# Decoder layer in split fp32: projection add moved behind the low parts, expert scaling and value splits on GpSimd, end of the memory stage reordered

## The edit

In short: in steps without a head pair VectorE adds the projection behind the low parts of `pT`; in steps 0 of a group the eight casts and low parts of Wo are spread over the step; in the last group GpSimd makes the low parts of the values and scales the experts' rows; in the lead the sums of a pair's blocks stand ahead of the low parts of Wo; at the end of the memory stage `add_memory(5)` stands behind the memory step 16, and the weights Wv are loaded and split earlier, from the other half of their buffer; the loads of bq and z are issued by ScalarE.

```diff
 # SyncE
             for m in range(MH):
-                if m == 5:
-                    sp.wait_ge(tr_done, tr("wqa", 3) + 1)
-                    sp.dma_start(bq_all, ...)
-                    sp.dma_start(z_all, ...)
+                if m == 6:
                     sp.wait_ge(tr_done, tr("mem", EARLY - 1) + 1)
                     sp.dma_start(mem[:, :, :], mem_heads[:, MH // 2:MH, :]).then_inc(mem_loaded, 16)
...
             sp.wait_ge(fold_done, MH)
+            load_wkv(0, 1)
             sp.dma_start(wo_raw, wo_rows[:, 0:GH, :]).then_inc(wo_loaded, 16)
...
             sp.wait_ge(rden_ready, 2 * NT)
-            for w in range(2):
-                load_wkv(w)
+            load_wkv(1, 0)
 # GpSimd
             for p in range(PAIRS):
                 form_sums(p)
-            for k in range(2 + NT, 2 + 2 * NT):
+
+            def v_low(g, t):
+                pool.wait_ge(v_hi, 8 * g + t + 1)
+                nc.gpsimd.tensor_tensor(v_ring[:, t % 2, :, 1, :], v_raw[:, t % 2, :, :],
+                                        v_ring[:, t % 2, :, 0, :].bitcast(F), ALU.subtract).then_inc(v_lo, 1)
+
+            def scale_expert(e):
+
+                if e >= 2:
+                    pool.wait_ge(out_written[e % 2], 16 * (e // 2))
+                pool.wait_ge(e_sum_ready, e + 1)
+                nc.gpsimd.tensor_tensor(e_out_of(e), e_xn_of(e), top[:, e % 2, 2, 2:3].broadcast_to([P, D]),
+                                        ALU.mult).then_inc(e_weighted, 1)
+                pool.wait_ge(e_weighted, e + 1)
+                nc.gpsimd.tensor_tensor(e_out_of(e), e_out_of(e), resid[:, e, :], ALU.add).then_inc(e_scaled, 1)
+
+            for t in range(1, NT):
+                if t >= 3:
+                    scale_expert(t - 3)
+                if t >= 2:
+                    root(NT + t)
+                if t < NT - 1:
+                    v_low(KV - 1, t + 1)
+            for k in range(2 * NT, 2 + 2 * NT):
                 root(k)
 # TensorE
-            for k in (6, 7):
-                pe.wait_ge(mm_act, mm_act_count(mm("klat", k)))
-            pe.wait_ge(sig_lo, 2 * NT)
+            pe.wait_ge(mm_act, mm_act_count(mm("klat", 6)))
             for p in range(LEAD + 1):
                 pair = (p, p % 2)
                 product_1(pair)
                 if p == 0:
+                    pe.wait_ge(mm_act, mm_act_count(mm("klat", 7)))
+                    pe.wait_ge(sig_lo, 2 * NT)
                     pe.wait_ge(t_lo, 2)
 # ScalarE
+                if i == 4:
+                    act.dma_start(bq_all, ...)
+                    act.dma_start(z_all, ...)
...
                 if t == 0 and not first_step:
                     act.wait_ge(wo_loaded, 16 * g + 16)
-                    for h in range(GH):
-                        if h < GH - 1:
-                            act.wait_ge(wo_used, (GH - 1) * (g - 1) + h + 1)
-                        else:
-                            act.wait_ge(proj_done, 8 * g)
+                    for h in range(4):
+                        act.wait_ge(wo_used, (GH - 1) * (g - 1) + h + 1)
                         wo_high(g, h)
...                     # behind the casts of pT and oT:
+                if t == 0 and not first_step:
+                    act.wait_ge(proj_done, 8 * g)
+                    for h in range(4, GH):
+                        wo_high(g, h)
 # VectorE, end of the memory stage (ScalarE's casts of Wv and Wk move in the same way)
             for i in range(2 * NT + 4):
                 if i < 2 * NT + 2:
                     memory_step(i)
-                else:
-                    wkv_low(i - 2 * NT - 2, wkv2, (i - 2 * NT) * KC)
+                if i == 2 * NT:
+                    add_memory(output_in(i - 1))
+                if i in (2 * NT, 2 * NT + 1):
+                    wkv_low(0, wkv2, 2 * KC, 1, (2 * (i % 2), 2 * (i % 2) + 1))
+                if i == 2 * NT + 2:
+                    wkv_low(1, wkv2, 3 * KC, 0)
                 if output_in(i):
                     x_low(tr("latent", output_in(i) - 1), output_in(i) - 1)
-                if output_in(i) is not None:
+                if output_in(i) is not None and i != 2 * NT - 1:
                     add_memory(output_in(i))
 # VectorE, lead
                 if p < LEAD:
                     sum_u3(p)
-                for h in range(2 * p, min(2 * p + 2, GH)):
-                    wo_low(0, h)
-                if p == LEAD - 1:
-                    v_low(0, 0)
-                if p < LEAD:
                     sum_21(p)
                     sum_22(p)
                     sum_u4(p)
+                    wo_low(0, 2 * p)
                     sum_12(p)
+                    wo_low(0, 2 * p + 1)
+                if p == LEAD - 1:
+                    v_low(0, 0)
 # VectorE, attention step
+            def add_projection(n, t):
+                dve.wait_ge(proj_done, n)
+                rows = resid[:, (t - 1) % NT, :]
+                nc.vector.tensor_tensor(rows, rows, bank[7][:, :], ALU.add).then_inc(proj_added, 1)
...
                     if t >= 4:
-                        scale_expert(t - 4)
+                        add_mix(t - 4)
                     expert_rows(t - 2)
...
-                if not (last_group and t == 7):
+                if not last_group:
                     v_low(g, t + 1)
-                if last_group and t >= 4:
-                    add_mix(t - 4)
-                if t == 0 and not first_step:
-                    for h in range(GH):
-                        wo_low(g, h)
...
-                if not first_step:
-                    dve.wait_ge(proj_done, n)
-                    rows = resid[:, (t - 1) % NT, :]
-                    nc.vector.tensor_tensor(rows, rows, bank[7][:, :], ALU.add).then_inc(proj_added, 1)
+                if t == 0 and p is not None and not first_step:
+                    for h in range(2):
+                        wo_low(g, h)
+                if p is not None and not first_step:
+                    add_projection(n, t)
                 for bb in range(2):
                     dve.wait_ge(pT_hi, 2 * n + bb + 1)
                     low(pT[:, bb, 1, :], bank[bb][:, :], pT[:, bb, 0, :]).then_inc(pT_lo, 1)
+                if p is None:
+                    add_projection(n, t)
+                if t == 0 and not first_step:
+                    for h in range(2 if p is not None else 0, 4):
+                        wo_low(g, h)
...                     # behind the low parts of oT:
+                if t == 0 and not first_step:
+                    for h in range(4, GH):
+                        wo_low(g, h)
...
-            scale_expert(NT - 4)
             add_mix(NT - 4)
```

More of the change, by code:

```diff
@@ L309, in decoder_layer @@
         mix_done = sem("mix_done")
+        e_weighted = sem("e_weighted")
         e_scaled = sem("e_scaled")
@@ L404, in load_ctx, with load_wkv @@
                   .then_inc(ctx_loaded[i], 16)
-            def load_wkv(w, halves=(0, 1)):
+            def load_wkv(w, raw, halves=(0, 1)):
                 for i in halves:
-                    sp.dma_start(wkv_raw[:, w, 2 * i:2 * i + 2, :], (wv_rows, wk_rows)[w][:, 2 * i:2 * i + 2, :])\
+                    sp.dma_start(wkv_raw[:, raw, 2 * i:2 * i + 2, :], (wv_rows, wk_rows)[w][:, 2 * i:2 * i + 2, :])\
                       .then_inc(wkv_loaded[w][i], 16)
             sp.dma_start(ctx_raw[:, 0, :], ctx_tiles[:, 0, :]).then_inc(ctx_loaded[0], 16)
-            load_wkv(0, (0,))
+            load_wkv(0, 0, (0,))
             sp.dma_start(ctx_raw[:, 1, :], ctx_tiles[:, 1, :]).then_inc(ctx_loaded[4], 16)
-            load_wkv(0, (1,))
+            load_wkv(0, 0, (1,))
             for i in range(1, 4):
                 load_ctx(i)
-            load_wkv(1)
+            load_wkv(1, 1)
             for i in range(4):
@@ L429, in _ @@
             for m in range(MH):
-                if m == 5:
-                    sp.wait_ge(tr_done, tr("wqa", 3) + 1)
-                    sp.dma_start(bq_all, bq_heads.broadcast_to([P, MH, P])).then_inc(rows_loaded, 16)
-                    sp.dma_start(z_all, attn_z.rearrange("(a m) n -> a m n", a=1).broadcast_to([P, MH, P]))\
-                      .then_inc(rows_loaded, 16)
+                if m == 6:
                     sp.wait_ge(tr_done, tr("mem", EARLY - 1) + 1)
@@ L1078, in half_blocks, with wkv_high @@
                 return tr_bank(k)[:, :].rearrange("p (a c n) -> p a c n", a=2, c=2)
-            def wkv_high(w, wkv, loads, chunks=range(KC)):
+            def wkv_high(w, wkv, loads, raw, chunks=range(KC)):
                 for c in chunks:
@@ L1084, in wkv_high @@
                         act.wait_ge(wkv_loaded[w][c // 2], 16 * loads)
-                    high(wkv(0, w)[:, c, :], wkv_raw[:, w, c, :]).then_inc(wkv_hi, 1)
+                    high(wkv(0, w)[:, c, :], wkv_raw[:, raw, c, :]).then_inc(wkv_hi, 1)
             def ctx_high(t):
@@ L1109, in _ @@
             ctx_high(0)
-            wkv_high(0, wkv1, 1, (0, 1))
+            wkv_high(0, wkv1, 1, 0, (0, 1))
             ctx_high(1)
```

(22 more changed lines are left out.)

## What the kernel has to compute

```python
x = x + memory_attention(layernorm(x))       # L0_attn: 8 memory heads, elu+1, M, z, Wo
x = x + cross_attention(layernorm(x), ctx)   # L0_xattn: 32 heads, 4 key/value heads
x = x + experts(layernorm(x))                # L0_ffn: 64 experts, 8 are kept

# cross_attention
q = (latents @ Wq).reshape(b, q_len, N_KV_HEADS, N_GROUPS, HEAD_DIM)
k = (concat([ctx, latents]) @ Wk).reshape(b, kv_len, N_KV_HEADS, HEAD_DIM)
v = (concat([ctx, latents]) @ Wv).reshape(b, kv_len, N_KV_HEADS, HEAD_DIM)
attn = softmax(einsum('bqhgd,bkhd->bhgqk', q, k) * scale)
out = einsum('bhgqk,bkhd->bqhgd', attn, v).reshape(b, q_len, N_HEADS * HEAD_DIM) @ Wo

# experts
scores = softmax(flat @ router_weight.T + router_bias)
topk_w, topk_idx = top_k(scores, 8)
out = flat * topk_w.sum(-1) + w_dense @ expert_bias
```

## Where the time went without the edit

| | before |
|---|---|
| time, median of 3 runs (lowest to highest) | 746.28 us (743.97 to 746.4) |
| profiled execution: time, its span | 744.54 us, 742.7 us |
| PE busy | 700.6 us, 94% of the span |
| DVE busy | 513.9 us, 69% |
| ACT busy | 350.4 us, 47% |
| POOL (GpSimd) busy | 98.9 us, 13% |
| share of the chain that ended last: PE, DVE, issue | 79%, 9%, 5% |
| mean granted TensorE clock | 0.986 |

### Its profile

One profiled execution on the slowest core, in us unless ns is written; L12 is line 12 of the kernel. 1 busy time (PEld: TensorE's weight loads), 2 busy tenths in 40 slices (PEclk: granted clock), 3 DMA queues, 4 the chain that ended last, 5 costly groups with the idle time before them and its releaser, 6 DMA issues.

```text
span 742.7 us, 10999 instructions
## 1 busy us (share of the span) xinstructions
PE 700.6 (94%) x3562; PEld 582.4 (78%) x3562; DVE 513.9 (69%) x1089; ACT 350.4 (47%) x1042; POOL 98.9 (13%) x105
## 2 busy tenths in 40 slices
PE   8999899998999989999999999999999997898886
PEld 7878688886887768888887888887888876676664
DVE  3773867777616787767679677678676567577676
ACT  4444655554334354544455454357444346445341
POOL 0174300000111221011011011011020000001000
PEclk9999999999999999999999999999999998999998
DMA  9888500003234548324235443343633133111101
GB/s 328 308 268 258 196 3 1 1 0 128 86 127 150 169 150 261 118 88 133 89 115 160 151 141 99 99 141 96 216 114 106 66 114 99 52 44 49 58 15 56
DMA packets 69997, 90.14 MB, mean 121 GB/s; under 512 B 4224, under 2 KB 47232, under 8 KB 69952
## 3 DMA queue, kind: packets, MB, share of 16 engines
q1 hardware_dynamic: 65344, 81.18, 34.0%
q10 hardware_dynamic: 4608, 8.39, 3.0%
HBM read 62.29 MB, written 27.26 MB: 121 GB/s over the span
## 4 chain that ended last, share of the span: by engine, by line
PE 79%; DVE 9%; issue 5%; DMA 2%; ACT 2%; POOL 2%; SPq 0%; POOLq 0%; DVEq 0%; ACTq 0%
PE bank L877 20%; PE bank L808 18%; PE bank L632 14%; PE bank L946 6%; PE bank L998 6%; PE bank L778 5%; PE bank L973 4%; PE bank L623 1%; DMA raw<-in_L_attn_Wo 1%; DVE probs L1728 1%; PE bank L745 1%; DVE negmax L1710 1%; PE bank L711 1%; DVE forms L1341 1%; PE bank L667 1%
## 5 line engine op out<-in xcount | busy, mean ns | idle before, releaser
L877 PE MATMUL bank<-regA,oT 128*128 128x512 f32 x768 | 182.6, 391 | 1.4 <-DVE oT L1341 1.4
L877 PEld LDWEIGHTS bank<-regA,oT 128*128 128x128 f32 x768 | 143.1, 188 | 31.2 <-DVE oT L1341 1.8
L1268 ACT ACTIVATE probs<-bank,negmax 128x128 f32<-128x128 f32 x256 | 90.1, 377 | 43.9 <-DVE negmax L1710 43.9
L808 PE MATMUL bank<-xnT,forms 128*128 128x512 f32 x384 | 97.2, 397 | 3.6 <-DVE qbuf L1544 2.9
L1028 ACT CAST oT<-bank 128x512 fp32r<-128x512 f32 x64 | 37.6, 588 | 106.3 <-PE bank L998 103.3
L808 PEld LDWEIGHTS bank<-xnT,forms 128*128 128x128 f32 x384 | 70.0, 188 | 19.1 <-DVE qbuf L1544 4.6
L808 PE MATMUL bank<-regC,forms 128*128 128x512 f32 x288 | 74.9, 398 | 0.7 <-DVE qbuf L1544 0.7
L632 PE MATMUL bank<-regC,xnT 128*128 128x512 f32 x256 | 68.4, 399 | 0.0
L1028 ACT CAST pT<-bank 128x512 fp32r<-128x512 f32 x64 | 35.1, 592 | 69.7 <-PE bank L973 69.4
L998 PE MATMUL bank<-pT,v_ring 128*128 128x512 f32 x192 | 51.1, 403 | 17.0 <-issue 17.0
L946 PEld LDWEIGHTS bank<-k_ring,qbuf 128*128 128x128 f32 x512 | 63.2, 194 | 2.7
(11 more groups left out here) (148 smaller groups left out, 1091.4 us busy)
## 6 DMA issues: line engine op xcount, KB each, us to landing
q_dram<-qbuf SPq DMA_DIRECT2D x32, 512.0 KB, 2.9
qbuf<-q_dram SPq DMA_DIRECT2D x31, 512.0 KB, 4.6
raw<-in_L_attn_Wo SPq DMA_DIRECT2D x8, 1024.0 KB, 8.0
raw<-in_L_xattn_Wo SPq DMA_DIRECT2D x4, 2048.0 KB, 10.0
wq_raw<-in_L_xattn_Wq SPq DMA_DIRECT2D x16, 512.0 KB, 4.3
k_ring<-keys_dram SPq DMA_DIRECT2D x32, 128.0 KB, 3.3
v_raw<-vals_dram SPq DMA_DIRECT2D x64, 64.0 KB, 3.4
rawk<-in_L_xattn_Wv SPq DMA_DIRECT2D x4, 512.0 KB, 3.9
```

The source lines that it names most:

```text
L808: last = nc.tensor.matmul(k_bank[:, :], forms[:, p[1], a, i, c, :], right(b)[:, c, :], start=j == 0, stop=j == 5)
L877: last = nc.tensor.matmul(bank[7][:, :], oT[:, a, h, :], wo[:, b, h, :], start=h == 0 and i == 0, stop=h == GH - 1 and i == 2)
L1268: last = nc.scalar.activation(probs[:, bb, p, :], bank[bb][:, p * P:(p + 1) * P], ACT.Exp, bias=negmax[:, bb, p:p + 1], accum_out=rowsum[: ...
```

## Timing with the edit

Change in run time: -2.6%.

The changed kernel takes 725.54 us (median of 4 runs, 724.95 to 728.17) against 745.13 us before (4 runs, 743.97 to 746.4): a ratio of 0.9744, with a 95% interval of 0.9711 to 0.9776, or 19.6 us less. A ratio here is an estimate with its interval and not the quotient of the two medians (0.9737 here), so the two can differ by a few tenths of a per cent. The profiled execution took 725.05 us and has a span of 723.3 us.

A forecast was written before the change was run, and what follows sets the result against it. The prediction took TensorE, busy for 94% of the span, to bound the kernel. Its terms summed to 18.1 us; it took 16 us off 746.3 us and predicted 730.5 us, between 725 and 738 us.

The forecast's parts named there:

- the eight short waits of 1.43 us: Product with the values, steps without a pair: low parts of pT ready before the projection ends, so eight waits go, 11.4 us.
- the long wait behind the low parts of Wo: Product with the values, behind eight low parts of Wo: spreading these saves 1.8 us of its 4.1 us.
- scaling ahead of the root: GpSimd, last group: two passes of 2.8 to 3.2 us make the root late by 0.65 us in five steps, 3.3 us lost.
- the forecast's strongest way to a slower kernel: GpSimd slows under VectorE's load, two passes take over 6 us, root late by 4 us in five steps; about 748 us.
- the lead: Lead: a pair's sums stop waiting behind Wo, 2.6 us of 3.6 us gained.
- the end of the memory stage: Memory stage's end: the scaling no longer waits behind add_memory, 2.2 us gained.
- the steps 0 of groups 1 and 2: Steps 0 of groups 1 and 2: 1.4 us gained.
- earlier loads in the memory stage's front: Split of the context stage's Wo released earlier by uncertain loads: 1 us counted of 3.2 us.
- the clock: Behind the removed idle stretches: lower granted clocks there may give 1 us more.
- the discount: Whole kernel: freed stretches often meet the next wait, so 16 us is taken off, not the sum of 18.1 us.

## Afterwards

### Why the total came in, and which steps of the forecast failed

The forecast was 730.5 us, between 725 and 738 us; the kernel took 725.54 us, inside the range and 5 us under the likeliest case.

The main cause of the 19.6 us is where VectorE adds the projection in the nine steps that have no head pair left. Before, the add stood ahead of the low parts of the transposed probabilities; it waited for the projection's last matmul, and TensorE then waited 1.43 us for the low parts with nothing else to do, 4.1 us in the step with eight low parts of Wo. Changing this order alone in the kernel before took 13.2 us off by the ratio (0.9823, 0.9781 to 0.9864), and undoing it alone in the changed kernel brought it from 725.5 to 739.8 us. The last nine steps and the tail took 144.2 us before, 129.9 us after the whole change, 129.9 us with the order alone, and 143.2 us with the order alone undone.

Step by step:

- The forecast took 11.4 us for the eight short waits of 1.43 us. The mechanism held, the size was a little small. With the order alone a late step shrank from 14.35 to 12.66 us, by 1.69 us: beside the 1.43 us of wait the product now follows the projection without a gap (it starts 2.98 us after the projection's late part before and 1.39 us after, 0.15 us more than the wait) and the next scores follow the product 0.1 us sooner. With the whole change the step took 12.77 us; the other 0.1 us is GpSimd's cost, below.
- It took 1.8 us for the long wait behind the low parts of Wo. The two steps around it went from 27.94 to 24.21 us. 1.58 us of these 3.7 us is the second step's own short wait, so the long one gave 2.15 us. The sum is near, its parts are others: the wait shrank by 3.7 us, from 4.1 to 0.4 us; behind it the clock no longer fell, which had cost 2.2 us (see the bullet on the clock); and new waits, 1.3 us for the low parts of oT and 1.1 and 0.7 us for the probabilities, took more than half of this back. The order alone gave 2.9 us of the 3.7, the spread of Wo the other 0.8.
- It charged 3.3 us to GpSimd for scaling ahead of the root, 0.65 us in each of five steps. **This step failed.** The two passes took 1.04 and 1.29 us, 2.3 us together and not 2.8 to 3.2; the root started only 0.24 us later, and ran in 0.55 us, where it took 1.00 us beside VectorE's scaling. The rows were ready 0.2 us sooner. The cost appeared elsewhere: the second normalisation of the probabilities ran 1.02 us beside GpSimd's value split, where it took 0.69 us. With all of GpSimd's part put back on VectorE a late step took 12.67 us and the kernel 722.97 us, a ratio of 0.9737 that cannot be told from the change's 0.9744. So this part gained nothing, and by one trace it cost 0.1 us in a late step, 0.5 us in one step and 0.8 us in the last nine steps and the tail. The times alone do not exclude 3.3 us; in the trace there is no place for it. Nor did the two passes slow to over 6 us, the forecast's strongest way to a slower kernel.
- It took 2.6 us for the lead, where the sums of a pair no longer stand behind two low parts of Wo. **This step failed too.** From the first product of a pair to the second attention step the kernel took 57.70 us before and 58.15 us after. A wait moved: ScalarE's casts now wait 9.4 us in all for the loads of Wq, which they did not before. By the trace that load is released by the low parts of the pair's forms (the sums and parts of Wq that the products use) and is issued as late as before, 6.7 to 48.6 us behind the first product of a pair before and 7.4 to 49.0 us after, while all that uses it comes sooner; behind it stand a cast, four sums on GpSimd and more casts and low parts, and TensorE's waits there, 3.6 us in five with the longest 1.0 us, became 3.9 us in three with the longest 2.0 us. The forecast counted the wait that was named and did not ask for the next one in the same loop. With the lead alone put back the stage took 58.4 us, inside the 56.5 to 59.2 us of five profiled kernels with the new lead. The times do not resolve it (726.62 us against 725.54 us, from separate sets of runs), so a gain of up to 2 us is neither shown nor excluded.
- It took 2.2 us for the end of the memory stage, as if the whole wait went. 2.0 us came in the profiled executions, and with add_memory alone put ahead of the step again the wait of 2.2 us was back and the stage took 87.1 us, not 85.2 us. But that the number is near is luck, for the wait did not go as a whole: 1.5 us of waits stand in its place, 0.6 us less. With the old end TensorE also ran slower behind the wait: the granted clock in the five microseconds there was 0.80 (before) and 0.66 (add_memory put back), and 1.00 after, and 24 matmuls took 7.3 us and not 5.7 us. In one profiled kernel with the old end (the kernel before with only the projection's order changed) the clock did not fall; its stage took 86.8 us, 1.6 us more than after, with a wait of 1.0 us for the low parts of the weights Wv, which the changed kernel loads and splits earlier. The parts of the two edits were not measured apart.
- It took 1.4 us for the steps 0 of groups 1 and 2. 2.0 us came, and with Wo's work in one row again the stretch took 315.8 us, not 313.7 us.
- It took 1 us for earlier loads in the memory stage's front. This cannot be shown. The wait for the folded Wo was 3.2 us and is 3.4 us, and the stage behind the first memory query was 24.9 us before, 25.1 us after, and 22.5 to 26.5 us in six profiled kernels that are alike there.
- It took 1 us for the clock. More than this came in the profiled executions. Behind the wait of 4.1 us the granted clock was 0.51 before, in 620 to 625 us, and 1.00 after; the 22 matmuls of the product and the scores took 5.4 us up to the next one's start, where one step earlier they took 3.2 us. These 2.2 us are in the balance of the long wait above, and the fall at the memory stage's end is in the bullet on that end. The fall in the memory stage's front is in both executions.
- It missed 0.9 us between the first values of the latents and the first product of a pair, which all kernels with the changed waits of the first product show (44.1 to 44.2 us, not 45.1 to 45.5 us); no run took that edit alone.
- It took 2 us off its sum of 18.1 us because freed stretches often meet the next wait, and wrote 730.5 us where 746.3 less 16 is 730.3 us. That the sum of the terms is near is in part luck. The last nine steps and the tail gave 14.3 us, where the terms for them come to 9.9 us, and the lead stage became 0.4 us longer, where 2.6 us was counted: 4.4 us too little and 3.0 us too much. Of the 5 us between forecast and result 2.1 are the discount, 0.2 the slip, 1.2 a median before that came to 745.1 us and not 746.3 us with a fourth run, and 1.5 the terms.

### What to carry to other kernels

Where an engine makes several results in a row, put the one that the bounding engine waits for ahead of one that itself waits for that engine: here an order alone was worth 13 us of 745, with the same work on every engine. Before moving work off a busy engine, see whether its end is on the path: VectorE lost 1.2 us of work in a step (0.75 and 0.42 us) and the step became no shorter. And where a wait of a loop is to go, follow the loop's other chain (here load, cast, sums, cast, low part) for the length that it allows, before the whole wait is counted. What a wait costs is more than its length where the granted clock falls behind it: here one of 4.1 us cost 2.2 us more.

### What the runs showed of the hardware

A GpSimd instruction and a VectorE instruction with two inputs in SBUF delay each other, whichever of the two starts first. The root of one column took 0.99 to 1.01 us when VectorE's scaling, which has two large inputs in SBUF, had started just ahead of it, and 0.55 us beside VectorE's add_mix, one of whose inputs lies in PSUM. The normalisation of the probabilities took 1.02 us behind GpSimd's value split and 0.69 us without. The split itself took 1.24 us when it started 0.04 us behind a normalisation and 0.91 us when it started 0.37 us behind one; in both cases it ended 0.59 us after that normalisation. The Trainium skill, SBUF — State Buffer, section "Who interferes with whom", says that a VectorE instruction with two SBUF inputs and a GpSimd instruction that reads SBUF exclude each other, and that the one that comes second is blocked until the first is done. This case's trace agrees in the main: the split started at 670.38 us and ended at 671.62 us, and the normalisation that started at 671.15 us ended at 672.17 us, 0.33 us later than 0.69 us would have brought it. That is 0.55 us behind the split's end and not 0.69 us, so a small part of it was not held up.

The granted clock falls behind some idle stretches of TensorE and not behind others that look alike. These are stretches of five microseconds (busy us of each engine, granted clock, DMA share, GB/s), first of the kernel before, where its wait of 4.1 us ends at 622.16 us:

```profile
620.00:625.00 5.00, 2.84 (x7) 2.30 (x8) 3.22 (x6) 0.78 (x2) 0.00 (x0) 0.51 0.31 84
```

then of the changed kernel:

```profile
620.00:625.00 5.00, 3.19 (x19) 2.17 (x18) 2.83 (x6) 3.73 (x17) 1.16 (x1) 1.00 0.70 189
625.00:630.00 5.00, 5.00 (x31) 4.41 (x30) 4.04 (x8) 2.44 (x8) 0.00 (x0) 1.00 0.17 57
```

and of the kernel with the lead undone, which has the same code in this place:

```profile
620.00:625.00 5.00, 3.15 (x16) 2.14 (x15) 3.46 (x8) 3.78 (x18) 0.64 (x1) 1.00 0.41 112
625.00:630.00 5.00, 5.00 (x19) 3.94 (x20) 2.15 (x4) 0.76 (x2) 0.52 (x1) 0.66 0.45 130
```

In these two TensorE was idle for 1.8 us of the first five, and the clock fell to its lower level, 1.2 GHz, in one of them only, which cost 1.4 us. So a difference of one or two microseconds between two profiled executions can be the clock's.
